# Layer 0 of a two-layer attention kernel: the widened reciprocal sums are written by ScalarE instead of VectorE

## The chip, the cores and the metric

The kernel runs on one NeuronCore of a Trainium2 chip. The core has five engines that run their own instruction queues and meet only at semaphores: TensorE (PE in the profile; its weight loads are PEld), VectorE (DVE), ScalarE (ACT), GpSimd (POOL) and SyncE (SP), which here issues the transfers. The metric is the device time of one execution in microseconds; lower is better. Three runs of the kernel before gave a median of 4869.17 us (4867.91 to 4870.14).

## The reference, cut to what matters

Two attention layers follow each other, each with a group norm ahead of it and a residual add behind it. Of layer 0 (4 heads of 64, 256 rows i of 256 positions each):

```python
q, k, v = proj(wq), proj(wk), proj(wv)
g = jax.nn.sigmoid(proj(wg_w) + wg_b.reshape(1, NH, C, 1, 1))
scores = jnp.einsum('bhcij,bhcik->bhijk', q, k) * scale + bias[:, :, None, :, :]
a = jax.nn.softmax(scores, axis=-1)
o = g * jnp.einsum('bhijk,bhcik->bhcij', a, v)
return jnp.einsum('oc,bcij->boij', wrep_w, o) + wrep_b.reshape(1, C_Z, 1, 1)
```

The softmax is divided late: the kernel weighs the values with unnormalised exponentials, and multiplies the result by the gate over the sum of the exponentials. So each row needs the reciprocal of its sums, 4 heads x 256 positions, laid out as the output is (head and channel on the partitions, position on the columns). Layer 1 has 8 heads of 32 and 128 rows, and does the same.

## The kernel before, in words

The work comes in three stages: a pass over the input for the statistics and the bias (to about 400 us), layer 0 row by row (about 400 to 2930 us), layer 1 row by row (to the end).

Each engine has its own hand-written program. `each_row` calls a function `row0` for each of the 256 rows of layer 0, with four rows in one turn of the loop. Within a row the engine goes through the heads h = 0 to 3, and works on three rows at once: `nxt`, the projections of the next row; `cur`, the scores and exponentials of this row r; `prv`, the end of row r - 1. What stands where in these functions is the order on that engine; nothing is reordered later.

The work around the change, in row r, by engine:

- TensorE (`row0`, lines 599 to 654): at h = 0 it projects q and then k of row r + 1 (L599), makes scores of head 0 (L539) and turns the probabilities of head 2 of row r - 1 (L560). At h = 1 it makes the scores of head 1, turns head 3 of row r - 1, weighs the values of the first two heads (L576, `weigh_values`), and then turns the widened reciprocals (L585, `turn_sums`), for which it waits on the semaphore `wide`. Behind that, at h = 2 and 3, stand the scores of heads 2 and 3, more turns, the second half of the weighing, the projections of g (L599) and v (L630), and the output product of row r - 1 (L636).
- VectorE (`row0`): at h = 0 the low part of q (L944), bias and running maximum of head 0 (L911, two instructions and two reads of the accumulator into `nmax`), then `invert_sums` of row r - 1: the reciprocal of 128x8 sums (L917) and a copy of it into `rwide`, 128x512, with an input that repeats each value 64 times (L919). Then the low part of k (L944), and the maxima of heads 1, 2, 3 with the gates over the sums (L927) and the gated outputs (L935) between them.
- ScalarE (`row0`): at h = 0 it copies q and k of row r + 1 out of PSUM (L766, L768), copies the turned probabilities of head 2 of row r - 1 (L748, `copy_turned`), and takes the exponentials of head 0 (L742: two of them, each with a read of its accumulator). At h = 1 it copies turned head 3 of row r - 1 and takes the exponentials of head 1; so on for h = 2, 3, with the gates (L755) at h = 3.
- GpSimd: normalises two rows at a time (`norm_pair`) and keeps the running sums for layer 1's norm (`sum_pair`, L422 to L425), which start when the second row of a pair has been written.
- SyncE: issues the transfers. None of its instructions is touched.

The reciprocals are thus made by VectorE at h = 0 of the next row, and TensorE's wait for them stands at the end of h = 1.

Of the kernel before, what the change touches and what calls it, by code (L numbers as in the profile page):

```python
# [25 lines left out]
ACT = mybir.ActivationFunctionType  # L26
# [4 lines left out]
P = 128  # L31
# [6 lines left out]
def wait(eng, sem, value):  # L38

    if isinstance(value, int) and value <= 0:  # L40
        return
    eng.wait_ge(sem, value)
# [28 lines left out]
def two_layers(nc, x, ln_w, ln_b, wq0, wk0, wv0, wg0, wb0, wg0_b, wrep, wrep_b,  # L71
               pair_bias1, wq1, wk1, wv1, wg1, wg1_b, wo1, bo1, ident, out):
    C, H, W = x.shape
    JT = W // P
    NH0 = wb0.shape[1]
    D0 = wq0.shape[1] // NH0
    NH1 = pair_bias1.shape[0]
# [16 lines left out]
    with ExitStack() as ctx:  # L94
        def sb(name, shape, dt=F32):
            return ctx.enter_context(nc.sbuf_tensor(name, shape, dt))
# [72 lines left out]
        rinv = sb("rinv", [P, 2 * NH1])  # L169
        rwide = sb("rwide", [P, JT, MT * P])  # L170
# [37 lines left out]
        S0, S1 = layer_sems(0), layer_sems(1)  # L208
# [503 lines left out]
        @block.scalar  # L712
        def _(act):

            def chunk(i, k):
                n, par = i * 4 + k, k % 2
                act.wait_ge(a_loaded[k], i * 48 + 48)
                wait(act, a_sum, n * 2)
                nc.scalar.activation(sq[:, par], xa[k], ACT.Square).then_inc(a_sq, 1)
                act.wait_ge(a_mm, n + 1)  # L720
                wait(act, a_stored[par], (i * 2 + k // 2) * 48)
                nc.scalar.activation(prod[:, par].rearrange("p (h n) -> p h n", n=BANK), psA[par],
                                     ACT.Copy).then_inc(a_out, 1)

            for k in range(4):
                chunk(0, k)
            with act.Fori(1, NCH // 4) as i:
                for k in range(4):
                    chunk(i, k)

            def sqrt_of(col, n, count):
                act.wait_ge(st_var, count)
                nc.scalar.activation(st[:, col, 0:n], st[:, col - 1, 0:n], ACT.Sqrt).then_inc(st_sqrt, 1)

            sqrt_of(1, GROUPS, 1)
            sqrt_of(5, 1, 2)
            act.wait_ge(setup_done, SETUP_OPS)

            def exponentials(S, r, h, nh, par):
                act.wait_ge(S["max"], r * nh + h + 1)  # L740
                for t in range(JT):
                    nc.scalar.activation(p_sb[:, h % 4, t, :], psS[h % 2][:, t, :], ACT.Exp,  # L742
                                         bias=nmax[:, par, 2 * h + t:2 * h + t + 1], scale=-1.0,
                                         accum_out=rsum[:, par, 2 * h + t:2 * h + t + 1]).then_inc(S["exp"], 1)

            def copy_turned(S, g, h):
                act.wait_ge(S["t"], g + 1)
                nc.scalar.activation(pT_sb[:, h], psT[h % 2], ACT.Copy).then_inc(S["pt"], 1)  # L748

            def gates(S, r, bank, par, half_bias):  # L750

                act.wait_ge(S["g"], r + 1)
                wait(act, S["gr"], r - 1)
                for m in range(MT):
                    last = nc.scalar.activation(th_sb[:, par, m, :], psJ[bank][:, m, :], ACT.Tanh,  # L755
                                                bias=half_bias[:, m:m + 1], scale=0.5)
                last.then_inc(S["ge"], 1)

            def row0(b, k, prv, cur, nxt):
                r = b * 4 + k  # L760
                par = (k + 1) % 2
                for h in range(NH0):
                    if nxt and h == 0:
                        wait(act, l0_stacked[par], (b * 2 + (k - 1) // 2 + 1) * (16 * 4 * HH0))
                        act.wait_ge(S0["q"], r + 2)
                        nc.scalar.activation(qk_sb[:, par, 0], psJ[0], ACT.Copy, scale=-SCALE0).then_inc(S0["qh"], 1)  # L766
                        act.wait_ge(S0["k"], r + 2)
                        nc.scalar.activation(qk_sb[:, par, 2], psJ[1], ACT.Copy).then_inc(S0["kh"], 1)  # L768
                    if nxt and h == 3:
                        gates(S0, r + 1, 0, par, gb0)  # L770
                    if (cur and h >= 2) or (prv and h < 2):
                        copy_turned(S0, r * NH0 + h - 2, (h - 2) % NH0)
                    if cur:
                        exponentials(S0, r, h, NH0, k % 2)

            each_row(act, H, 4, row0)

            sqrt_of(1, GROUPS, 3)

            def row1(b, k, prv, cur, nxt):  # L780
                r = b * 2 + k
                par = (k + 1) % 2
                for h in range(NH1):
                    if nxt and h == 0:
                        act.wait_ge(S1["xt"], r + 2)
                        nc.scalar.activation(xnT[:, 0], psJ[0], ACT.Copy).then_inc(S1["xh"], 1)
                    if nxt and h == 2:
                        for hh in range(HH1):
                            wait(act, l1_stacked[par][hh], (b + k) * (16 * HH1))
                        act.wait_ge(S1["q"], r + 2)  # L790
                        nc.scalar.activation(qk_sb[:, par, 0], psJ[1], ACT.Copy, scale=-SCALE1).then_inc(S1["qh"], 1)
                    if nxt and h == 3:
                        act.wait_ge(S1["k"], r + 2)
                        nc.scalar.activation(qk_sb[:, par, 2], psJ[0], ACT.Copy).then_inc(S1["kh"], 1)
                    if (cur and 2 <= h < 6) or (prv and h == 1):
                        copy_turned(S1, r * NH1 + h - 2, (h - 2) % NH1)
                    if nxt and h == 6:
                        gates(S1, r + 1, 0, par, gb1)
                    if cur:
                        exponentials(S1, r, h, NH1, k % 2)  # L800

            each_row(act, NR1, 2, row1)
# [3 lines left out]
        def _(dve):  # L806
# [87 lines left out]
            wide = [P, NH0 * JT, W]  # L894
# [19 lines left out]

            def invert_sums(S, r, nh, par):
                dve.wait_ge(S["exp"], (r + 1) * nh * 2)
                v.reciprocal(rinv[:, 0:nh * JT], rsum[:, par, 0:nh * JT]).then_inc(S["den"], 1)  # L917
                dve.wait_ge(S["den"], r + 1)
                v.tensor_copy(rwide[:].rearrange("p t (h e) -> p t h e", h=nh),  # L919
                              rinv[:, 0:nh * JT].rearrange("p (h t) -> p t h", t=JT).unsqueeze(3)  # L920
                              .to_broadcast([P, JT, nh, MT * P // nh])).then_inc(S["wide"], 1)
# [69 lines left out]
            def row1(b, k, prv, cur, nxt):  # L991
                r = b * 2 + k
                par = (k + 1) % 2
                for h in range(NH1):
                    if prv and h == 4:
                        gate_outputs(S1, r - 1)
                    if cur:
                        bias_and_max(S1, r, h, NH1, k % 2, nbias1)
                    if nxt and h == 0:
                        low_part(xnT[:, 1], xnT[:, 0], psJ[0], 1.0, S1["xh"], S1["xte"], r + 2)  # L1000
                    if (cur and h >= 6) or (prv and h == 0):
                        dve.wait_ge(S1["t"], r * NH1 + h - 1)
                        v.tensor_copy(pT_sb[:, (h - 2) % NH1], psT[h % 2]).then_inc(S1["ptv"], 1)
                    if prv and h == 1:
                        invert_sums(S1, r - 1, NH1, par)
                    if nxt and h == 2:
                        low_part(qk_sb[:, par, 1], qk_sb[:, par, 0], psJ[1], -SCALE1, S1["qh"], S1["qe"], r + 2)
                    if nxt and h == 3:
                        low_part(qk_sb[:, par, 3], qk_sb[:, par, 2], psJ[0], 1.0, S1["kh"], S1["ke"], r + 2)
                    if prv and h == 3:  # L1010
                        gates_over_sums(S1, r - 1, 2, par)
                    if nxt and h == 5:
                        copy_values(S1, r + 1, 1, par)
                    if prv and h == 7:
                        dve.wait_ge(S1["out"], r)
                        dve.wait_ge(S1["res"], r)
                        wait(dve, e_stored[par], (b - (k == 0)) * 16)
                        v.tensor_tensor(y_sb[:, par], psJ[2], r_b[:, par], ALU.add).then_inc(S1["fin"], 1)  # L1018

            each_row(dve, NR1, 2, row1)  # L1020


# [41 lines left out]
```

## Time and profile before

| | |
|---|---|
| median of three runs | 4869.17 us |
| profiled execution, its span (the page gives no other time of it) | 4874.6 us |
| PE, DVE, ACT, POOL busy over the span | 94%, 82%, 78%, 45% |
| PE busy in layer 0 (400 to 2900 us) | 97.5% |
| PE busy in layer 1 (3000 to 4800 us) | 100% |

Busy time is the time in which an engine executes. An idle stretch of an engine is put down to whatever released it. The granted clock of TensorE is 1.00 of its full 2.4 GHz in both layers. Matmuls are pipelined and their recorded ends are modelled, so the starts of matmuls are the surer marks; the text below measures a row by the start of its q projection.

### The profile page before, as it was taken

The numbers are of one execution on the slowest core, as the hardware profiler recorded it, in microseconds if no ns is written. First come the engines' busy times: TensorE is split into PE (matmuls) and PEld (weight loads), VectorE is DVE, ScalarE is ACT, GpSimd is POOL, SyncE is SP. The second block draws the span as 40 slices with busy tenths as digits, with TensorE's granted clock in tenths as the row PEclk, the third lists the DMA queues.
The fourth block names the chain that finished last, engine by engine and source line by source line (L and its number), as shares of the span: only waits on it lengthen the run. The fifth ranks groups of instructions, "written<-read, shape, count | busy, mean of one in ns | idle before, by whom it ended". The sixth has DMA issues, their size and how long they took to land.

```text
span 4874.6 us, 136268 instructions
## 1 busy us (share of the span) xinstructions
PE 4590.1 (94%) x40196; PEld 3608.2 (74%) x40196; DVE 3974.1 (82%) x12015; ACT 3814.8 (78%) x11656; POOL 2183.1 (45%) x1950
## 2 busy tenths in 40 slices
PE   4549999999999999999999998999999999999999
PEld 0007777777777777777777776888888888888887
DVE  6767888878887888878887886888888888888888
ACT  3437888888888888888888886888888888888887
POOL 3005555555555555555555543333333333333333
PEclk7769999999999999999999999999999999999999
DMA  9874444554454445554444443444434444344443
GB/s 332 323 272 126 129 131 132 133 135 131 131 132 129 130 131 132 133 135 130 132 132 129 130 118 82 106 106 105 108 104 106 106 106 108 104 106 106 106 107 92
DMA packets 492432, 648.94 MB, mean 133 GB/s; under 512 B 82672, under 2 KB 319600, under 8 KB 492400
## 3 DMA queue, kind: packets, MB, share of 16 engines
q1 hardware_dynamic: 492400, 648.55, 48.2%
q8 instruction: 16, 0.26, 0.0%
q14 instruction: 16, 0.13, 0.0%
HBM read 242.42 MB, written 70.25 MB: 64 GB/s over the span
## 4 chain that ended last, share of the span: by engine, by line
PE 85%; DVE 8%; DMA 3%; SPq 2%; issue 2%; ACT 1%; POOL 0%; DVEq 0%; POOLq 0%; ACTq 0%
PE ps L560 16%; PE ps L576 13%; PE ps L599 11%; PE ps L654 10%; PE ps L539 8%; PE ps L550 5%; PE ps L636 5%; PE ps L585 4%; DVE rwide L919 4%; PE ps L630 3%; PE ps L702 3%; PE ps L690 3%; DVE ps L911 2%; DMA p_sb<-in_ln_b_dram 1%; PE ps L507 1%
## 5 line engine op out<-in xcount | busy, mean ns | idle before, releaser
L742 ACT ACTIVATE p_sb<-ps,nmax 128x256 f32<-128x256 f32 x4096 | 1915.7, 476 | 499.2 <-DVE nmax L911 486.3
L911 DVE CUSTOM_DVE_ANT_0 ps<-ps,nbias 128x256 f32<-128x256 f32 x4096 | 1661.6, 447 | 420.2 <-PE ps L550 225.0
L560 PE MATMUL ps<-ident_sb,p_sb 128*128 128x128 f32 x8192 | 1230.0, 273 | 0.3 <-ACT p_sb L742 0.3
L748 ACT ACTIVATE pT_sb<-ps 128x512 f32<-128x512 f32 x1664 | 1004.0, 603 | 122.7 <-PE ps L560 118.4
L560 PEld LDWEIGHTS ps<-ident_sb,p_sb 128*128 128x128 f32 x8192 | 960.0, 141 | 24.6 <-ACT p_sb L742 0.9
L742 ACT ACTIVATION_READ_ACCUMULATOR p_sb<-ps,nmax 128x1 f32 x4096 | 834.6, 204 | 0.0
L576 PE MATMUL ps<-pT_sb,v_sb 128*64 128x256 f32 (+1 forms) x8192 | 829.1, 388 | 0.0
L944 DVE SCALAR_TENSOR_TENSOR qk_sb<-ps,qk_sb 128x512 f16<-128x512 f32 x768 | 528.6, 688 | 201.9 <-ACT qk_sb L766 196.0
L539 PE MATMUL ps<-stacked 128*128 128x256 f16 x4096 | 615.9, 273 | 4.1 <-DMA stacked<-qk_sb 2.8
L422 POOL TENSOR_TENSOR sqr<-x 128x512 f32<-128x512 f32 x128 | 133.0, 1039 | 1067.9 <-DVE x L976 1067.9
L911 DVE DVE_READ_ACCUMULATOR2_ANT nmax<- 128x1 f32 x4096 | 579.4, 141 | 0.0
L576 PEld LDWEIGHTS ps<-pT_sb,v_sb 128*64 128x64 f32 (+1 forms) x8192 | 355.2, 122 | 246.4 <-issue 85.6
L454 POOL TENSOR_TENSOR ya<-ya,mean_r 128x512 f32<-128x512 f32 x128 | 164.3, 1283 | 622.7 <-DMA ya<-x_dram 617.0
L539 PEld LDWEIGHTS ps<-stacked 128*128 128x128 f16 x4096 | 401.1, 98 | 46.4 <-DMA stacked<-qk_sb 3.1
L460 POOL TENSOR_TENSOR sq<-ya,bo_sb 128x512 f32<-128x512 f32 x128 | 163.5, 1277 | 553.1 <-DVE sq L1018 553.1
L550 PE MATMUL ps<-stacked 128*128 128x256 f16 x2048 | 393.8, 274 | 3.9 <-ACT p_sb L742 2.5
L755 ACT ACTIVATE th_sb<-ps,gb 128x256 f32<-128x256 f32 x768 | 325.0, 483 | 17.1 <-PE ps L654 1.0
L507 PE MATMUL ps<-ya,wb_sb 128*32 128x512 f32 x256 | 180.4, 847 | 154.7 <-DVE ya L814 153.5
L919 DVE COPY rwide<-rinv 128x512 f32<-128x512 f32 x384 | 301.9, 786 | 13.2
L585 PE MATMUL ps<-ident_sb,rwide 128*128 128x128 f32 x1536 | 240.9, 279 | 63.0 <-DVE rwide L919 63.0
L935 DVE TENSOR_TENSOR og_sb<-ps,gr_sb 128x512 f32<-128x512 f32 x384 | 265.7, 692 | 40.8 <-PE ps L576 1.0
L403 POOL TENSOR_TENSOR xln<-x_in,mean_r 128x512 f32<-128x512 f32 x128 | 162.2, 1267 | 302.1 <-DVE tall L902 292.5
(129 smaller groups left out, 8096.7 us busy)
## 6 DMA issues: line engine op xcount, KB each, us to landing
stacked<-qk_sb SPq DMA_DIRECT2D x3072, 64.0 KB, 2.0
stacked<-qk_sb SPq DMA_DIRECT2D x1024, 128.0 KB, 2.3
x_in<-in_x_dram SPq DMA_DIRECT2D x128, 256.0 KB, 3.1
w_in<-in_ln_w_dram SPq DMA_DIRECT2D x128, 256.0 KB, 3.4
b_in<-in_ln_b_dram SPq DMA_DIRECT2D x128, 256.0 KB, 3.6
x_dram<-x SPq DMA_DIRECT2D x128, 256.0 KB, 2.3
ya<-x_dram SPq DMA_DIRECT2D x128, 256.0 KB, 2.7
out_dram<-sq SPq DMA_DIRECT2D x128, 256.0 KB, 2.2
```

The costliest lines, as they stand in the source:

```text
L539: last = mm(psS[h % 2][:, t, :], stacked0[:, par, hh, 0, m, t * P:(t + 1) * P], stacked0[:, par, hh, 1 + a, m, :], start=(a == 0), stop=(a ...
L550: last = mm(psS[h % 2][:, t, :], stacked1[:, par, hh, 0, m, t * P:(t + 1) * P], stacked1[:, par, hh, 1, m, :], start=True, stop=True)
L560: last = nc.tensor.transpose(psT[h % 2][:, u, t * P:(t + 1) * P], p_sb[:, h % 4, t, u * P:(u + 1) * P], ident_sb[:])
L576: last = mm(psO[lo:lo + d, m, :], v_sb[:, par, u, h * d:(h + 1) * d], pT_sb[:, h, u, :], start=(u == 0), stop=(u == JT - 1), skip_group_ch ...
L585: last = nc.tensor.transpose(psJ[bank][:, m, t * P:(t + 1) * P], rwide[:, t, m * P:(m + 1) * P], ident_sb[:])
L599: last = mm(psJ[bank][:, m, :], w[:, a, m * P:(m + 1) * P], xr[c], start=(n == 0), stop=(n == 2))
L654: last = mm(psJ[bank][:, m, :], w[:, a, c, m * P:(m + 1) * P], xnT[:, e, c, :], start=(c + n == 0), stop=(c == MT - 1 and n == 2))
L742: nc.scalar.activation(p_sb[:, h % 4, t, :], psS[h % 2][:, t, :], ACT.Exp, bias=nmax[:, par, 2 * h + t:2 * h + t + 1], scale=-1.0, accum_o ...
L748: nc.scalar.activation(pT_sb[:, h], psT[h % 2], ACT.Copy).then_inc(S["pt"], 1)
L911: last = v.tensor_tensor_reduce(psS[h % 2][:, t, :], psS[h % 2][:, t, :], nbias[:, h, t, :], 1.0, BIG, ALU.add, ALU.min, nmax[:, par, 2 * ...
L919: v.tensor_copy(rwide[:].rearrange("p t (h e) -> p t h e", h=nh), rinv[:, 0:nh * JT].rearrange("p (h t) -> p t h", t=JT).unsqueeze(3) .to_ ...
L944: v.scalar_tensor_tensor(out=dst.rearrange("p m j -> p (m j)"), in0=src.rearrange("p m j -> p (m j)"), scalar=scale, in1=high.rearrange("p ...
```

## The change

In layer 0 the copy of the reciprocals into `rwide` leaves VectorE's `invert_sums` and becomes an activation with the function Copy on ScalarE, with the same output pattern and the same repeating input. It stands at h = 1 of row r, ahead of the copy of the turned probabilities, and waits for the reciprocal (`den`) and for TensorE's reading of the row before (`r`). VectorE's reciprocal now also waits until the widening of the row before is done (`wide`). In layer 1 the same two instructions stand where they stood, the second in a function of its own, and its reciprocal gets the same wait.

```diff
+            def widen_sums0(r):
+                act.wait_ge(S0["den"], r + 1)
+                wait(act, S0["r"], r)
+                nc.scalar.activation(rwide[:].rearrange("p t (h e) -> p t h e", h=NH0),
+                                     rinv[:, 0:NH0 * JT].rearrange("p (h t) -> p t h", t=JT).unsqueeze(3)
+                                     .to_broadcast([P, JT, NH0, D0]), ACT.Copy).then_inc(S0["wide"], 1)
...
+                    if prv and h == 1:
+                        widen_sums0(r - 1)
                     if nxt and h == 3:
                         gates(S0, r + 1, 0, par, gb0)
                     if (cur and h >= 2) or (prv and h < 2):
...
             def invert_sums(S, r, nh, par):
                 dve.wait_ge(S["exp"], (r + 1) * nh * 2)
+                wait(dve, S["wide"], r)
                 v.reciprocal(rinv[:, 0:nh * JT], rsum[:, par, 0:nh * JT]).then_inc(S["den"], 1)
+
+            def widen_sums(S, r, nh):
                 dve.wait_ge(S["den"], r + 1)
                 v.tensor_copy(rwide[:].rearrange("p t (h e) -> p t h e", h=nh),
...
                     if prv and h == 1:
                         invert_sums(S1, r - 1, NH1, par)
+                        widen_sums(S1, r - 1, NH1)
```

On ScalarE, in a row of layer 0, the rows of before stand so; `qk_sb` are the copies of q and k, `pT_sb` the turned probabilities, `p_sb` the exponentials, and what an instruction waits for stands in brackets:

```order
L766 ACTIVATE qk_sb<-ps 128x512 [waits l0_q,l0_stacked0]
L768 ACTIVATE qk_sb<-ps 128x512 [waits l0_k]
L748 ACTIVATE pT_sb<-ps 128x512 [waits l0_t]
L742 ACTIVATE p_sb,rsum<-ps,nmax 128x256 [waits l0_max]
L742 ACTIVATE p_sb,rsum<-ps,nmax 128x256
L748 ACTIVATE pT_sb<-ps 128x512 [waits l0_t]
L742 ACTIVATE p_sb,rsum<-ps,nmax 128x256 [waits l0_max]
```

Now, in the same row on ScalarE (L773 and L775 are the L766 and L768 of before):

```order
L773 ACTIVATE qk_sb<-ps 128x512 [waits l0_q,l0_stacked0]
L775 ACTIVATE qk_sb<-ps 128x512 [waits l0_k]
L748 ACTIVATE pT_sb<-ps 128x512 [waits l0_t]
L742 ACTIVATE p_sb,rsum<-ps,nmax 128x256 [waits l0_max]
L742 ACTIVATE p_sb,rsum<-ps,nmax 128x256
L753 ACTIVATE rwide<-rinv 128x512 [waits l0_r,l0_den]
L748 ACTIVATE pT_sb<-ps 128x512 [waits l0_t]
L742 ACTIVATE p_sb,rsum<-ps,nmax 128x256 [waits l0_max]
```

The widening stands behind both exponentials of head 0 and ahead of the second copy of turned probabilities.

On VectorE, before, at the head of a row:

```order
L944 SCALAR_TENSOR_TENSOR qk_sb<-ps,qk_sb 128x512 [waits l0_qh]
L911 ISA ps,nmax<-ps,nbias 128x256 [waits l0_s]
L911 ISA nmax 128x1
L911 ISA ps,nmax<-ps,nbias 128x256
L917 RECIPROCAL rinv<-rsum 128x8 [waits l0_exp]
L919 COPY rwide<-rinv 128x512 [waits l0_den]
L944 SCALAR_TENSOR_TENSOR qk_sb<-ps,qk_sb 128x512 [waits l0_kh]
L911 ISA ps,nmax<-ps,nbias 128x256 [waits l0_s]
```

And now on VectorE (L956 is the L944 of before, L920 the L911, L927 the L917):

```order
L956 SCALAR_TENSOR_TENSOR qk_sb<-ps,qk_sb 128x512 [waits l0_qh]
L920 ISA ps,nmax<-ps,nbias 128x256 [waits l0_s]
L920 ISA nmax 128x1
L920 ISA ps,nmax<-ps,nbias 128x256
L927 RECIPROCAL rinv<-rsum 128x8 [waits l0_wide,l0_exp]
L956 SCALAR_TENSOR_TENSOR qk_sb<-ps,qk_sb 128x512 [waits l0_kh]
L920 ISA ps,nmax<-ps,nbias 128x256 [waits l0_s]
```

The copy is gone, the reciprocal has one more wait, and what stood behind the copy follows the reciprocal directly. TensorE's, GpSimd's and SyncE's instructions stand as before.

## Rows read from the trace of the kernel before

**Rows 1.** The page: the span, and PE's busy time.

```profile
span 4874.6 us, 136268 instructions
...
PE 4590.1 (94%) x40196; PEld 3608.2 (74%) x40196; DVE 3974.1 (82%) x12015; ACT 3814.8 (78%) x11656; POOL 2183.1 (45%) x1950
```

**Rows 2.** Busy us by engine in a stretch: layer 0, then layer 1; granted clock behind.

```profile
400.00:2900.00 2500.00, 2438.44 (x20070) 1926.71 (x20069) 2004.56 (x6021) 2019.74 (x6023) 1398.65 (x1251) 1.00 0.50 131
...
3000.00:4800.00 1800.00, 1800.00 (x17907) 1516.81 (x17905) 1578.74 (x5325) 1528.69 (x5082) 675.10 (x605) 1.00 0.41 106
```

**Rows 3.** rwide in layer 0: ns min/median/max; who waited (us, times).

```profile
L919 DVE COPY rwide<-rinv x255: 426/430/1512, 400.3 to 2927.4; 128x512 f32<-128x512 f32 x128
...
PE ps L585: 62.5, 127
```

**Rows 4.** Timeline of PE over two rows: start us, us, what [idle before].

```profile
1503.18 0.82 PE L599 MATMUL ps<-xparts,q_parts 128*128 128x256 f16 x6
...
1506.33 1.08 PE L576 MATMUL ps<-pT_sb,v_sb 128*64 128x256 f32 x8
1507.91 0.63 PE L585 MATMUL ps<-ident_sb,rwide 128*128 128x128 f32 x4 [0.49 <-DVE rwide L919]
...
1513.41 0.82 PE L599 MATMUL ps<-xparts,q_parts 128*128 128x256 f16 x6
...
1517.58 0.65 PE L585 MATMUL ps<-ident_sb,rwide 128*128 128x128 f32 x4
...
1523.11 0.82 PE L599 MATMUL ps<-xparts,q_parts 128*128 128x256 f16 x6
```

**Rows 5.** Timeline of VectorE and GpSimd over the same two rows.

```profile
1506.20 1.27 POOL L425 TENSOR_TENSOR sum<-sum,sqr 128x512 f32<-128x512 f32 x1
1506.25 1.51 DVE L919 COPY rwide<-rinv 128x512 f32<-128x512 f32 x1
...
1514.50 1.16 POOL L415 TENSOR_TENSOR xparts<-xln,xparts 128x512 f16<-128x512 f32 x1
1516.48 0.43 DVE L919 COPY rwide<-rinv 128x512 f32<-128x512 f32 x1
...
1518.15 0.14 DVE L911 DVE_READ_ACCUMULATOR2_ANT nmax<- 128x1 f32 x1
```

**Rows 6.** Timeline of ScalarE over the same two rows.

```profile
1505.56 0.60 ACT L748 ACTIVATE pT_sb<-ps 128x512 f32<-128x512 f32 x1 [0.28 <-PE ps L560]
1506.19 0.48 ACT L742 ACTIVATE p_sb<-ps,nmax 128x256 f32<-128x256 f32 x1
...
1507.11 0.59 ACT L748 ACTIVATE pT_sb<-ps 128x512 f32<-128x512 f32 x1
...
1514.27 0.60 ACT L766 ACTIVATE qk_sb<-ps 128x512 f16<-128x512 f32 x1 [0.52 <-PE ps L599]
...
1516.43 0.47 ACT L742 ACTIVATE p_sb<-ps,nmax 128x256 f32<-128x256 f32 x1
...
1517.34 0.59 ACT L748 ACTIVATE pT_sb<-ps 128x512 f32<-128x512 f32 x1
1518.33 0.47 ACT L742 ACTIVATE p_sb<-ps,nmax 128x256 f32<-128x256 f32 x1 [0.39 <-DVE nmax L911]
```

**Rows 7.** ScalarE's groups over the run: busy us, mean ns | idle before.

```profile
L742 ACT ACTIVATE p_sb<-ps,nmax 128x256 f32<-128x256 f32 x4096 | 1915.7, 476 | 499.2 <-DVE nmax L911 486.3
L748 ACT ACTIVATE pT_sb<-ps 128x512 f32<-128x512 f32 x1664 | 1004.0, 603 | 122.7 <-PE ps L560 118.4
L742 ACT ACTIVATION_READ_ACCUMULATOR p_sb<-ps,nmax 128x1 f32 x4096 | 834.6, 204 | 0.0
...
L722 ACT ACTIVATE prod<-ps 96x1024 f32<-96x1024 f32 x64 | 65.3, 1020 | 181.2 <-PE ps L507 165.0 <-DMA bias_parts<-prod 16.1
L719 ACT ACTIVATE sq<-abuf 128x1024 f32<-128x1024 f32 x32 | 33.6, 1050 | 19.8 <-DMA abuf<-in_ln_b_dram 19.6
...
L755 ACT ACT_TABLE_LOAD x2 | 2.6, 1283 | 0.0
```

## The prediction, made before the changed kernel ran

> **What bounds the kernel now.** I read the page first: TensorE is busy for 94% of the span of 4874.6 us [rows 1]. Busy time by stretch comes next, since the stages differ: in layer 1 TensorE has no idle time at all, in layer 0 it is busy for 2438.44 of 2500 us, all at clock 1.00 [rows 2]. So layer 0 has 61.6 us of TensorE idleness to give in that stretch, layer 1 none. Who waits for `rwide` in layer 0 explains nearly all of it: TensorE's turn of the sums (L585) waited 127 times, 62.5 us together, for VectorE's copy L919 [rows 3]. The copy is made 255 times in layer 0, so it is every second row that waits; the copy's shortest time is 426 ns and its longest 1512 ns.
>
> The timelines of two neighbouring rows show both kinds. I measure from the start of the q projection. The first row starts at 1503.18, the second at 1513.41, the third at 1523.11: a long row of 10.23 us and a short one of 9.70 [rows 4]. In the long row L585 starts at 1507.91, 4.73 us in, after 0.49 us of waiting; in the short one at 1517.58, 4.17 us in, without a wait. The difference in the rows' lengths, 0.53 us, is that wait (0.49 as recorded, with modelled ends of matmuls). The reason stands on VectorE: in the long row its copy starts at 1506.25, 0.05 us after GpSimd's sum L425 (1506.20 to 1507.47), and takes 1.51 us; in the short row GpSimd's L415 has ended at 1515.66, the copy starts at 1516.48 and takes 0.43 us [rows 5]. A copy that starts beside a running GpSimd instruction ends 0.29 us after it.
>
> So layer 0 is TensorE's own work plus one wait of about 0.53 us in every second row, 128 x 0.53 = 68 us in all. That is the most the change can win.
>
> **What the change removes.** VectorE loses L919, 0.43 or 1.51 us a row. As VectorE's own time this is worth nothing: its next consumers (low part of k, the maxima of head 1) come earlier, but in the short row, where the copy takes only 0.43 us, TensorE already waits for none of them. What counts is when `rwide` is ready.
>
> **What it adds.** ScalarE's copy stands behind both exponentials of head 0. Its start can be read: it takes the place at which L748 now starts, 1507.11 in the long row and 1517.34 in the short one, both 3.93 us into the row, the exponentials having begun 3.01 and 3.02 us in [rows 6]. The reciprocal that it waits for is done before the VectorE copy starts, 3.07 us in in both rows [rows 5], so `den` is not the last. Its other wait, for TensorE's reading of the row before, lies a row back. VectorE's new wait for `wide` is for the widening of the row before, also long done; the same holds for the wait that layer 1 gets, where TensorE has no idle time to lose or win.
>
> Its duration is not in the trace: ScalarE has no instruction that reads a repeated value from SBUF. The nearest rows are the copies of 128x512 out of PSUM, 0.60 us (L748); from PSUM to SBUF 1024 columns take 1.02 us (L722), from SBUF to SBUF 1.05 us (L719), 0.03 more [rows 7]. I take 0.60 + 0.03 = 0.63 us. Bounds, however far: from below the accumulator read of one column, 0.20 us, then 256 columns at 0.48 us; from above 1024 columns at 1.05 us [rows 7]. The way from a ScalarE copy to TensorE is in the long row: L748 ends at 1506.16 [rows 6], the L576 that needs it starts at 1506.33 [rows 4], 0.17 us. No table load comes with it: the copies of function Copy already stand among the exponentials, and L755 has only two loads in the whole run [rows 7].
>
> So TensorE's L585 can start 3.93 + 0.63 + 0.17 = 4.73 us into the row. In the long row it starts at 4.73 us today: nothing is won. In the short row it starts at 4.17: it is now late by 0.56 us. GpSimd is out of the way, but the widening has moved behind 0.92 us of exponentials, and that costs in every row what GpSimd costs in every second. Each short row becomes a long one:
>
> - long rows, 128: 0
> - short rows, 128: + 0.53 us each (the difference that the wait makes in rows' lengths), + 68 us
> - sum: + 68 us, on the profiled span 4874.6 to 4942.4; the span lies 5.4 us (0.1%) above the median of 4869.17, which gives 4937 us.
>
> What queues behind the added instruction: ScalarE's second L748 and the exponentials of head 1. In the short row L748 would move from 1517.34 by at most 0.63 to 1517.97 and end at 1518.57. TensorE needs it for the second half of the weighing, which stands behind the turn of the sums, scores and a turn of head 0, all of which move later by 0.53 themselves. The exponentials of head 1 have 0.39 us of idle time ahead of them in the short row, waiting for a maximum [rows 6] that is read out at 1518.15 [rows 5] and will now come earlier. They start at most 0.24 us later than today while TensorE is 0.53 us later, and ahead of the next row's q copy ScalarE still has 0.52 us of idle time [rows 6]. I cost this at nothing; were that cover gone, it is 0.24 us x 256 = 61 us more, 4998 us.
>
> **A rule that speaks the other way.** The trace shows a copy on VectorE stretched to 1.51 us beside GpSimd [rows 5]. The Trainium skill, page "SBUF — State Buffer", section "Who interferes with whom", states that a VectorE copy of this kind and GpSimd lock each other out of a shared port pair for a whole instruction, while ScalarE has ports of its own and waits for nobody; the rows above agree with its first half, and ScalarE's copies take 0.59 to 0.60 us in both rows [rows 6], beside GpSimd or not. By that rule alone the waits would go, and the time would be 4801 us; it is the first rival below.
>
> **Rivals.**
>
> 1. Faster: the widening is ready in time, so that TensorE's wait ends instead of spreading. Place: L585. It decides on the widening's duration. Per pair of rows the change is (s - 4.17) + (s - 4.73), s being the start of L585 in the row; that is zero at s = 4.45, a duration of 4.45 - 3.93 - 0.17 = 0.35 us. Below that the kernel wins: at the 0.20 us of the shortest ScalarE row, s = 4.30, the pair gains 0.30 us, 128 times 38 us, 4831 us. For all 68 us (4801) L585 would have to be free at 4.17, with the widening done 0.07 us after the exponentials, and no row is that short. For it: the repeated input is only 8 values a partition. Against: ScalarE's copies of 512 columns take 0.59 us and more [rows 6].
> 2. No change: the duration lies near 0.35 us, 4869 us. Against: even the 256 columns of L742 take 0.48 us [rows 7].
> 3. Much slower: the repeated pattern reads slowly, as 1024 columns do, 1.05 us. Then s = 5.15, the pair loses 0.98 + 0.42 = 1.40 us, 128 times 179 us, 5048 us. For it: no row shows such an input on ScalarE. Against: the same pattern makes VectorE's copy no slower than its other instructions of 128x512.
> 4. Slower by lateness on ScalarE: the queue behind the widening runs late into the next row, as worked out above, 4998 us. For it: ScalarE is busy 81% of layer 0 [rows 2], and 87% with 0.63 us more a row of 10 us. Against: the idle times of 0.39 and 0.52 us.
>
> **How the numbers follow.** I give my forecast 0.85, the first rival 0.04, the second 0.03, the third 0.04 and the fourth 0.04. The predicted time is the forecast's, 4937 us. With a duration of 0.48 us s is 4.58, the pair loses 0.41 - 0.15 = 0.26 us, 33 us in all, 4902 us; that is the low end, rounded to 4900. At the top, 0.74 us (0.11 over the value I take, for the unknown input pattern) gives s = 4.84, 0.67 + 0.11 = 0.78 us a pair, 100 us, 4969 us, rounded to 4970. A measurement of this kernel tells a change from none at about 0.2%, some 10 us: faster than that 0.04, within it 0.03, slower 0.93.
>
> **What would show it.** In the profile of the changed kernel, in layer 0: the widening on ScalarE at 0.60 to 0.66 us in all 256 rows, starting right behind the second accumulator read of head 0; TensorE's L585 waiting for it in every row, about 256 waits of 0.5 us, 125 to 135 us together; rows of even length, about 10.2 us; TensorE's busy share in 400 to 2900 us falling from 97.5% to about 95%; no ScalarE wait for `den`; layer 1 as before. It is wrong if L585 waits in some rows only, or if TensorE waits anew at another line, the weighing or the scores.

## The result, and the profile after

The changed kernel is slower: 4932.07 us, median of four runs (4928.04 to 4934.32), against 4869.66 us for the kernel before on the same chip. The ratio is 1.0125, with a 95% interval from 1.0111 to 1.0139, or 62 us. The forecast was 4937 us.

The page of the changed kernel, its span and its busy times; they answer to [rows 1]:

```profile
span 4929.8 us, 136905 instructions
...
PE 4587.6 (93%) x40196; PEld 3606.8 (73%) x40196; DVE 3711.0 (75%) x11759; ACT 4005.6 (81%) x11912; POOL 2161.7 (44%) x1950
```

TensorE has the same work and a longer span. VectorE has lost 263 us of busy time, ScalarE has gained 191, and neither of the two numbers is the change of the time.

Busy us by engine in layer 0 and in layer 1 of the changed kernel, in the columns of [rows 2]:

```profile
400.00:2900.00 2500.00, 2387.47 (x19608) 1882.59 (x19607) 1709.94 (x5638) 2156.13 (x6127) 1349.54 (x1226) 1.00 0.49 128
...
3060.00:4860.00 1800.00, 1800.00 (x17907) 1516.49 (x17906) 1575.11 (x5323) 1528.28 (x5082) 675.92 (x605) 1.00 0.41 106
```

In layer 0 TensorE's idle time in 2500 us has grown from 61.6 to 112.5 us, and its share of busy time has gone from 97.5% to 95.5%. Layer 1 still has none.

The new writer of `rwide` and who waited for it, over the whole run; it answers to [rows 3]:

```profile
L753 ACT ACTIVATE rwide<-rinv x256: 621/623/633, 387.9 to 2984.6; 128x512 f32<-128x512 f32 x128
...
PE ps L585: 117.6, 255
```

The two durations of VectorE's copy are gone: ScalarE takes 0.62 us in all 256 rows. But TensorE waits 255 times instead of 127, 117.6 us instead of 62.5.

TensorE over a row of the changed kernel, in the columns of [rows 4]:

```profile
1506.07 0.82 PE L599 MATMUL ps<-xparts,q_parts 128*128 128x256 f16 x6
...
1510.77 0.63 PE L585 MATMUL ps<-ident_sb,rwide 128*128 128x128 f32 x4 [0.46 <-ACT rwide L753]
...
1516.27 0.82 PE L599 MATMUL ps<-xparts,q_parts 128*128 128x256 f16 x6
...
1520.97 0.63 PE L585 MATMUL ps<-ident_sb,rwide 128*128 128x128 f32 x4 [0.46 <-ACT rwide L753]
```

The row is 10.20 us long, and so is its neighbour; L585 starts 4.70 us in, in both. Before, long rows had 10.23 and 4.73, short ones 9.70 and 4.17.

ScalarE in the same row, in the columns of [rows 6]:

```profile
1509.09 0.47 ACT L742 ACTIVATE p_sb<-ps,nmax 128x256 f32<-128x256 f32 x1
...
1509.91 0.20 ACT L742 ACTIVATION_READ_ACCUMULATOR p_sb<-ps,nmax 128x1 f32 x1
1510.00 0.62 ACT L753 ACTIVATE rwide<-rinv 128x512 f32<-128x512 f32 x1
1510.52 0.59 ACT L748 ACTIVATE pT_sb<-ps 128x512 f32<-128x512 f32 x1
1510.99 0.48 ACT L742 ACTIVATE p_sb<-ps,nmax 128x256 f32<-128x256 f32 x1
...
1517.13 0.60 ACT L773 ACTIVATE qk_sb<-ps 128x512 f16<-128x512 f32 x1 [0.53 <-PE ps L599]
```

The widening starts 3.93 us into the row, right behind the exponentials of head 0, ends at 1510.62, and TensorE starts 0.15 us later. The rest of ScalarE's row is not late: the exponentials of head 1 start 4.92 us in, as they did in the short row of before (1518.33 less 1513.41, [rows 4, 6]), and the next copy of q still has 0.53 us of idle time ahead of it.

### The profile page after: what moved, and what is told of

It reads as the page before. It is cut to its first block, busy times and chain, and to the rows that moved or that the text cites. A ratio compares the mean times of both kernels' runs of the same rounds, so it can differ in the third digit from the quotient of the medians.

```text
span 4929.8 us, 136905 instructions
## 1 busy us (share of the span) xinstructions
PE 4587.6 (93%) x40196; PEld 3606.8 (73%) x40196; DVE 3711.0 (75%) x11759; ACT 4005.6 (81%) x11912; POOL 2161.7 (44%) x1950
## 4 chain that ended last, share of the span: by engine, by line
PE 82%; ACT 7%; issue 3%; DMA 3%; DVE 2%; SPq 2%; POOL 0%; ACTq 0%; DVEq 0%; POOLq 0%
PE ps L560 16%; PE ps L599 11%; PE ps L576 10%; PE ps L654 10%; PE ps L539 9%; PE ps L550 5%; PE ps L636 4%; PE ps L585 4%; ACT p_sb L742 4%; PE ps L630 3%; PE ps L702 3%; PE ps L690 3%; ACT rwide L753 3%; DMA abuf<-in_ln_b_dram 1%; DMA p_sb<-in_ln_b_dram 1%
## 5 line engine op out<-in xcount | busy, mean ns | idle before, releaser
L920 DVE CUSTOM_DVE_ANT_0 ps<-ps,nbias 128x256 f32<-128x256 f32 x4096 | 1658.8, 446 | 749.1 <-PE ps L539 522.2
L956 DVE SCALAR_TENSOR_TENSOR qk_sb<-ps,qk_sb 128x512 f16<-128x512 f32 x768 | 517.0, 673 | 201.2 <-ACT qk_sb L773 195.3
L422 POOL TENSOR_TENSOR sqr<-x 128x512 f32<-128x512 f32 x128 | 133.0, 1039 | 1149.9 <-DVE x L988 1149.9
L920 DVE DVE_READ_ACCUMULATOR2_ANT nmax<- 128x1 f32 x4096 | 573.8, 140 | 0.0
L585 PE MATMUL ps<-ident_sb,rwide 128*128 128x128 f32 x1536 | 237.7, 277 | 118.0 <-ACT rwide L753 117.6
L585 PEld LDWEIGHTS ps<-ident_sb,rwide 128*128 128x128 f32 x1536 | 167.1, 140 | 227.1 <-issue 226.3
```

Source lines behind the costliest of these rows:

```text
L585: last = nc.tensor.transpose(psJ[bank][:, m, t * P:(t + 1) * P], rwide[:, t, m * P:(m + 1) * P], ident_sb[:])
L920: last = v.tensor_tensor_reduce(psS[h % 2][:, t, :], psS[h % 2][:, t, :], nbias[:, h, t, :], 1.0, BIG, ALU.add, ALU.min, nmax[:, par, 2 * ...
L956: v.scalar_tensor_tensor(out=dst.rearrange("p m j -> p (m j)"), in0=src.rearrange("p m j -> p (m j)"), scalar=scale, in1=high.rearrange("p ...
```

## Experiments

The theory: TensorE waits because the widening stands behind head 0's exponentials on ScalarE, and before, because GpSimd held VectorE's copy in every second row. The rivals: it is ScalarE's added work; it is the way from the reciprocal; it is a fixed cost; the long copy of before has another cause. Every ratio below is to the kernel before as measured again beside the run: its median was 4876.96 us beside four of the runs and 4874.31 us beside the other four. So ratios compare across runs, and times only roughly.

**The widening earlier on ScalarE.** In the changed kernel the reciprocal moves ahead of the low part of q, and the widening to h = 0.

```diff
 # VectorE
+                    if prv and h == 0:
+                        invert_sums(S0, r - 1, NH0, par)
                     if nxt and h == 0:
                         low_part(qk_sb[:, par, 1], qk_sb[:, par, 0], psJ[0], ...)
...
-                    if prv and h == 0:
-                        invert_sums(S0, r - 1, NH0, par)
...
 # ScalarE, behind the copies of q and k
-                    if prv and h == 1:
+                    if prv and h == 0:
                         widen_sums0(r - 1)
```

> From the changed kernel: the reciprocal moved ahead of the low part of q on VectorE, the widening on ScalarE moved to h = 0, behind the copy of k and ahead of the first copy of turned probabilities. Theory (place: TensorE waits because the widening stands behind head 0's exponentials): rwide is ready about 2.7 us into a row, well before the 4.17 us at which TensorE wants it, so its wait at the turn of the sums goes in all rows; rows of 9.70 us, 256 x 0.50 us less than the changed kernel: 4800 to 4808 us. Rival (load: ScalarE's 0.62 us more work a row is what costs): ScalarE does the same work, so the time stays near 4932 us.

Measured: 4810.13 us, ratio 0.9862 (0.9846 to 0.9879). Layer 0 by engine, and a row on TensorE and ScalarE:

```profile
400.00:2800.00 2400.00, 2400.00 (x19798) 1900.46 (x19796) 1749.77 (x5693) 2134.88 (x6185) 1362.53 (x1234) 1.00 0.51 135
...
1505.53 0.82 PE L599 MATMUL ps<-xparts,q_parts 128*128 128x256 f16 x6
...
1507.54 0.62 ACT L753 ACTIVATE rwide<-rinv 128x512 f32<-128x512 f32 x1
...
1509.70 0.66 PE L585 MATMUL ps<-ident_sb,rwide 128*128 128x128 f32 x4
...
1515.23 0.82 PE L599 MATMUL ps<-xparts,q_parts 128*128 128x256 f16 x6
```

The widening is the same 0.62 us on the same engine, done 2.63 us into the row; L585 starts 4.17 us in without a wait, the row is 9.70 us long, and TensorE has no idle time left in layer 0. The theory holds and the load does not explain the loss: 128 us lie between two places of one instruction (1.0125 less 0.9862, of about 4870). The reciprocal was moved too; moved alone, it changes nothing, as a run below shows.

**The widening a second time, unused.** The kernel before keeps VectorE's copy, and ScalarE makes a spare widening where the change put it.

```diff
+            def spare_widen0(r):
+                act.wait_ge(S0["den"], r + 1)
+                nc.scalar.activation(sum0[:, 0, 0:MT * P * JT]..., rinv[...]..., ACT.Copy).then_inc(S0["xh"], 1)
...
+                    if prv and h == 1:
+                        spare_widen0(r - 1)
...
+                if S is S0:
+                    wait(dve, S0["xh"], r)
```

> From the kernel before, with VectorE's copy kept as it is: ScalarE does the same widening once more, at the place where the change put it, into a spare buffer that nobody reads; VectorE's reciprocal also waits for the spare one of the row before. Theory (place): ScalarE's idle times cover its 0.52 us a row, TensorE waits in every second row as before, 4869 us within 8. Rival (load): ScalarE's added work delays what is behind it, 4900 us or more.

Measured: 4875.06 us, ratio 0.9996 (0.9986 to 1.0006), no change. VectorE's copy and TensorE's wait for it, 400 to 2880 us, and the spare widening in one row:

```profile
L929 DVE COPY rwide<-rinv x249: 426/429/1520, 403.7 to 2875.3; 128x512 f32<-128x512 f32 x125
...
PE ps L585: 61.0, 124
...
1506.56 0.82 PE L599 MATMUL ps<-xparts,q_parts 128*128 128x256 f16 x6
...
1510.48 0.62 ACT L752 ACTIVATE sum<-rinv 128x512 f32<-128x512 f32 x1
```

VectorE's copy and TensorE's wait are as in [rows 3], and the spare widening starts 3.92 us into the row, where the change has its own. ScalarE's added 0.62 us a row costs nothing as load; this is the cover that the prediction counted on.

**Twice in a row.** In the changed kernel the widening is preceded by one into a spare buffer.

```diff
                 wait(act, S0["r"], r)
+                nc.scalar.activation(sum0[:, 0, 0:MT * P * JT]..., rinv[...]..., ACT.Copy).then_inc(S0["xh"], 1)
                 nc.scalar.activation(rwide[:]..., rinv[...]..., ACT.Copy).then_inc(S0["wide"], 1)
...
 # VectorE, ahead of the reciprocal
+                if S is S0:
+                    wait(dve, S0["xh"], r)
```

> From the changed kernel: ScalarE widens twice in a row at the same place, first into a spare buffer, then into rwide. Theory (place): rwide is ready one issue interval of ScalarE later, about 0.52 us, TensorE waits about 0.98 us in every row, 256 x 0.52 = 133 us more: 5055 to 5075 us. Rival (the wait is set by something else than the end of the widening, so that one more instruction is covered in part): less than 60 us more, under 4990 us.

Measured: 5066.62 us, ratio 1.0393 (1.0375 to 1.0410). A row on TensorE:

```profile
1502.54 0.82 PE L599 MATMUL ps<-xparts,q_parts 128*128 128x256 f16 x6
...
1507.75 0.63 PE L585 MATMUL ps<-ident_sb,rwide 128*128 128x128 f32 x4 [0.98 <-ACT rwide L756]
```

L585 starts 5.21 us in, 0.51 later than in the changed kernel, and the time is 131 us longer (1.0393 less 1.0125): 256 rows by 0.51.

**A quarter of the columns.** In the changed kernel ScalarE writes 128 of the 512 columns; the kernel leaves out the other three quarters, which hold ones, so only its time can be read.

```diff
+            nc.gpsimd.memset(rwide[:], 1.0).then_inc(consts_set, 1)
...
-                nc.scalar.activation(rwide[:].rearrange("p t (h e) -> p t h e", h=NH0),
+                nc.scalar.activation(rwide[:].rearrange("p t (h e) -> p t h e", h=NH0)[:, :, :, 0:D0 // 4],
                                      rinv[:, 0:NH0 * JT].rearrange("p (h t) -> p t h", t=JT).unsqueeze(3)
-                                     .to_broadcast([P, JT, NH0, D0]), ACT.Copy).then_inc(S0["wide"], 1)
+                                     .to_broadcast([P, JT, NH0, D0 // 4]), ACT.Copy).then_inc(S0["wide"], 1)
```

> From the changed kernel, with three quarters of the widening left out (the rest of rwide holds ones): ScalarE writes 128 of the 512 columns at the same place. Theory (the wait follows the widening's end, one for one): it takes about 0.30 us instead of 0.62, TensorE's turn of the sums starts about 4.38 us into a row, waits 0.14 to 0.2 us in every row, 256 x 0.32 = 82 us less than the changed kernel: 0.995 to 0.998 of the kernel before, past the break-even of 0.35 us. Rival (a fixed cost of ScalarE's turn, not the columns, makes the wait): over 1.002 of the kernel before.

Measured: 4854.02 us, ratio 0.9960 (0.9946 to 0.9974). The widening, TensorE over a row, and layer 0 by engine:

```profile
L754 ACT ACTIVATE rwide<-rinv x242: 302/303/306, 408.4 to 2790.3; 128x128 f32<-128x128 f32 x121
...
1501.49 0.82 PE L600 MATMUL ps<-xparts,q_parts 128*128 128x256 f16 x6
...
1504.64 1.08 PE L577 MATMUL ps<-pT_sb,v_sb 128*64 128x256 f32 x8
1505.87 0.63 PE L586 MATMUL ps<-ident_sb,rwide 128*128 128x128 f32 x4
...
1511.38 0.82 PE L600 MATMUL ps<-xparts,q_parts 128*128 128x256 f16 x6
...
400.00:2800.00 2400.00, 2365.54 (x19430) 1865.41 (x19430) 1696.47 (x5586) 2060.99 (x6070) 1337.89 (x1213) 1.00 0.50 133
```

It takes 0.30 us, the turn of the sums starts 4.38 us in, and the row is 9.89 us long. The kernel has crossed to the faster side of the one before, as the break-even at a duration of 0.35 us asked. The wait is there as expected, though no wait is printed beside L586: L577 ends at 1505.72 and L586 starts at 1505.87, 0.15 us later, and over layer 0 TensorE is idle for 34.5 of 2400 us, 0.14 us for each of the 242 rows in that stretch. By its length the row is 0.19 us over the 9.70 us of a row without a wait; the recorded waits fall about 0.04 us short of the rows' lengths in the other kernels too; the ends of matmuls are modelled.

**Only the reciprocal earlier.** The first edit of the early widening alone: the reciprocal ahead of the low part of q, the widening left at h = 1.

```diff
+                    if prv and h == 0:
+                        invert_sums(S0, r - 1, NH0, par)
                     if nxt and h == 0:
                         low_part(qk_sb[:, par, 1], qk_sb[:, par, 0], psJ[0], ...)
...
-                    if prv and h == 0:
-                        invert_sums(S0, r - 1, NH0, par)
```

> From the changed kernel: only VectorE's reciprocal is moved, ahead of the low part of q; ScalarE's widening stays behind the exponentials of head 0. Theory (the widening waits for its turn on ScalarE, not for the reciprocal): nothing changes, TensorE waits 0.46 us in every row, 1.0125 of the kernel before within 0.002. Rival (the way from VectorE's reciprocal to ScalarE is part of the wait): the wait shrinks, under 1.008 of the kernel before.

Measured: 4940.22 us, ratio 1.0138 (1.0121 to 1.0155), no different from the changed kernel. The timeline of one row:

```profile
1500.61 0.19 DVE L927 RECIPROCAL rinv<-rsum 128x8 f32<-128x8 f32 x1
...
1503.72 0.62 ACT L753 ACTIVATE rwide<-rinv 128x512 f32<-128x512 f32 x1
...
1504.48 0.63 PE L585 MATMUL ps<-ident_sb,rwide 128*128 128x128 f32 x4 [0.47 <-ACT rwide L753]
```

The reciprocal is ready 2.9 us ahead of the widening, and nothing follows from it. ScalarE's order sets the widening's start.

**The reciprocal straight into the wide buffer.** From the kernel before: VectorE's reciprocal itself writes the 512 columns of `rwide`, and the copy is left out; the place stays.

```diff
-                        invert_sums(S0, r - 1, NH0, par)
+                        widen_reciprocals0(r - 1, par)
...
+                v.reciprocal(rwide[:].rearrange("p t (h e) -> p t h e", h=NH0),
+                             rsum[...].unsqueeze(3).to_broadcast([P, JT, NH0, MT * P // NH0])
+                             ).then_inc(S0["wide"], 1)
```

> From the kernel before: in layer 0 VectorE's reciprocal writes rwide directly from the repeated sums (128x512), and the copy is left out; ScalarE and the place are as before. Theory (before, every second row waited because the fast SBUF copy was held beside a running GpSimd instruction): a reciprocal of 512 columns is not held, takes 0.5 to 0.8 us in all rows, is ready at most 3.85 us into the row, TensorE does not wait: 4800 to 4808 us. Rival (VectorE is held beside GpSimd whatever it does from SBUF to SBUF): it shows two durations again, TensorE waits in every second row, 4865 to 4900 us.

Measured: 5712.58 us, ratio 1.1714 (1.1695 to 1.1734); both expected times missed. The reciprocal, and TensorE behind it:

```profile
L925 DVE RECIPROCAL rwide<-rsum x256: 3345/3349/3353, 391.2 to 3763.6; 128x512 f32<-128x512 f32 x128
...
1507.28 0.97 PE L585 MATMUL ps<-ident_sb,rwide 128*128 128x128 f32 x4 [2.10 <-DVE rwide L925]
1508.04 1.06 PE L539 MATMUL ps<-stacked 128*128 128x256 f16 x4
```

A reciprocal of 512 columns takes 3.35 us, not 0.5 to 0.8. Its duration is the same in all rows, whether GpSimd is at work beside it (as beside the one that starts at 1503.79) or not (beside the one at 1517.25), so it is not held. But that answers the question on the copy only from the side; the next two runs ask it directly.

**GpSimd kept away.** The kernel before, with two waits on GpSimd and nothing else.

```diff
                 wait(pool, S0["fin"], p * 2 + 2)
+                if not (isinstance(p, int) and p == NP - 1):
+                    wait(pool, S0["wide"], p * 2 + 3)
                 wait(pool, S0["sstep"], p * 3)
...
                 pool.wait_ge(S0["nstep"], p * 5 + 3)
+                wait(pool, S0["wide"], p * 2 - 2)
                 nc.gpsimd.tensor_tensor(xln[:, par], xln[:, par], b_in[:, par], ALU.add)...
```

> From the kernel before, VectorE, ScalarE and TensorE untouched: GpSimd alone gets two waits, so that none of its instructions runs while VectorE copies: its sums of a pair start only after the copy of the long row, and the last addition of the norm only after the copy of the short row. Theory (the long copy is a copy held by GpSimd's running instruction, and that is the whole of TensorE's wait): all 256 copies take 0.43 us, TensorE's wait at the turn of the sums goes, 0.985 to 0.988 of the kernel before, as with the early widening on ScalarE. Rival (the copy is long for what else goes on in every second row, transfers or the store of a pair): it stays at 1.5 us in every second row, 0.998 to 1.003.

Measured: 4805.93 us, ratio 0.9863 (0.9847 to 0.9880). VectorE's copies, a row's copy with GpSimd's next instruction, and layer 0 by engine:

```profile
L922 DVE COPY rwide<-rinv x247: 426/428/429, 407.1 to 2793.3; 128x512 f32<-128x512 f32 x124
...
1503.17 0.43 DVE L922 COPY rwide<-rinv 128x512 f32<-128x512 f32 x1
...
1503.75 1.28 POOL L410 TENSOR_TENSOR xln<-xln,b_in 128x512 f32<-128x512 f32 x1 [1.56 <-DVE rwide L922]
...
400.00:2800.00 2400.00, 2400.00 (x19793) 1900.49 (x19794) 1844.33 (x5939) 2035.79 (x5941) 1364.88 (x1238) 1.00 0.51 135
```

Every copy takes 0.43 us, and TensorE's idle time in layer 0 is gone. So the long copy of before was a copy held by GpSimd, and that was the whole of the wait. The Trainium skill, page "SBUF — State Buffer", section "Who interferes with whom", states the mechanism: GpSimd and a VectorE copy in one of its two-port modes lock each other out of a shared port pair, for the whole of the instruction that was issued first. The copies of 0.43 us here and of 1.51 us in [rows 5] agree.

**VectorE, both early.** The kernel before, with the reciprocal and the copy ahead of the low part of q.

```diff
+                    if prv and h == 0:
+                        invert_sums(S0, r - 1, NH0, par)
                     if nxt and h == 0:
                         low_part(qk_sb[:, par, 1], qk_sb[:, par, 0], psJ[0], ...)
...
-                    if prv and h == 0:
-                        invert_sums(S0, r - 1, NH0, par)
```

> From the kernel before: reciprocal and copy both stay on VectorE, and both move ahead of the low part of q. Theory (VectorE's copy is held beside whatever GpSimd instruction runs): at the new place it starts beside L422 or L415 and ends 0.2 to 0.4 us after that instruction, over 0.9 us in most rows; the low part of q, head 0's maximum and its exponentials are late by 0.6 to 1.0 us, and TensorE's wait moves from the turn of the sums to the scores of head 2, which need those exponentials; little is won, 0.990 to 1.003 of the kernel before. Rival (the early place alone is what counts, on whichever engine): TensorE waits nowhere in layer 0, 0.985 to 0.988.

Measured: 4810.22 us, ratio 0.9873 (0.9856 to 0.9889). My theory of this run fell and its rival held. The copies, and the two rows of a pair on VectorE and GpSimd:

```profile
L919 DVE COPY rwide<-rinv x247: 426/426/880, 408.4 to 2794.6; 128x512 f32<-128x512 f32 x124
...
1504.79 0.62 POOL L412 TENSOR_SCALAR xparts<-xln 128x512 f16<-128x512 f32 x1 [0.20 <-POOL xln L409]
...
1505.02 0.67 DVE L919 COPY rwide<-rinv 128x512 f32<-128x512 f32 x1
...
1514.23 0.43 DVE L919 COPY rwide<-rinv 128x512 f32<-128x512 f32 x1
...
1514.25 1.30 POOL L422 TENSOR_TENSOR sqr<-x 128x512 f32<-128x512 f32 x1 [7.55 <-DVE x L976]
```

I had the copy start just behind L422; it starts 0.02 us ahead of it, and it is L422 that is held, 1.30 us instead of the 1.04 that it takes in the kernel before. By the recorded times part of a held instruction is covered: L422 ends 0.89 us after the copy, 0.15 less than it takes alone, as the copy of [rows 5] ended 0.29 us after L425, 0.14 less than it takes alone. In the other row the copy meets the short L412 and loses 0.24 us; with the reciprocal starting later as well in that row, the low part of q behind the copy starts 1.85 us into the row instead of 1.49, and TensorE waits nowhere all the same. So the place is enough on either engine.

## Why the prediction was right, step by step

- **What bounds layer 0: right.** TensorE's own work plus one wait. Three different edits that take the wait away end at 0.9862, 0.9873 and 0.9863 of the kernel before, 62 to 67 us, against 68 us foreseen as the most that could be won, and in each TensorE's record has no idle time left.
- **Where the widening starts: right.** 3.93 us in, in the changed kernel too, behind the exponentials and not behind the reciprocal, which the run with the reciprocal alone moved confirms.
- **Its duration: right.** 0.63 foreseen from copies of plain input, 0.62 measured; the repeated input costs nothing extra.
- **The sum: right in kind, too large by a tenth.** The term was 0.53 us for each short row and nothing for each long one, 68 us; 62 us were measured. The way from ScalarE to TensorE was sized at 0.17 us and measured 0.15, and with the duration L585 starts at 4.70 instead of 4.73: short rows lose 0.50 us, long rows gain 0.03, 128 x 0.47 = 60 us. In the two profiles the first and the last q projection of layer 0 lie 59 us further apart than before.
- **The sign to look for: partly missed.** I foresaw 125 to 135 us of recorded waits at L585; it was 117.6 us in 255 waits of 0.46. I had added up 0.5 us a row, where the record, with its modelled ends, gave 0.49 even for the long row of 0.53. The rest of the sign came: TensorE's idle time of 112.5 us in 2500 is 0.46 us for each of the 245 rows, so it waits at no other line, and ScalarE has no recorded wait for the reciprocal.
- **What queues behind: right.** The spare widening costs nothing, no copy of q or exponential became late.
- **The rivals.** The first rival's cause is real: GpSimd held the copy, and its time, 4801 us, is about what the three runs without a wait reach (4802 to 4808 us by their ratios). It failed here because ScalarE was given the copy at a place where TensorE has to wait as long. The break-even at a duration of 0.35 us lies between the 0.30 us that won 0.4% and the 0.62 us that lost 1.25%. The wait follows the end of the widening nearly one for one: with that end at 4.23, 4.55 and 5.07 us into the row, L585 starts at 4.38, 4.70 and 5.21 (in the run with a quarter of the columns its line is L586).

## What to carry to other kernels

Before an operation is given to another engine, look at what stands ahead of it in that engine's order: freeing it from a contention of 1.08 us in every second row did not pay for standing behind 0.92 us of other work in every row. The reader's wait followed the time at which its input was ready, not who made it or how long. Where a copy takes two durations, look first on the engine that it may collide with: two waits on GpSimd, busy for 45% of the span, cured it here with no change to the busier engines.

## What the runs showed of the hardware that I had not expected

- VectorE's reciprocal goes by the column: 0.20 us for 8 columns and 3.35 us for 512, 6.25 ns a column, against 0.43 us for copying 512. The repeated input is not the reason: in the kernel before, reciprocals of 16 columns (layer 1) and of 32 (the statistics) read plain inputs and take 0.25 and 0.35 us, on the same line.
- Behind a wait of 2.10 us in every row TensorE ran slower for a while: in that run the scores at 1508.04 took 1.06 us instead of 0.60. The granted clock was 1.00 from 1504 to 1506 us, before and into the wait, 0.50 from 1508 to 1510, which is the lower level of 1.2 GHz, and 1.00 again from 1512 to 1514, at 2.4 GHz; over layer 0 it was 0.89:

```profile
400.00:2800.00 2400.00, 2020.08 (x14494) 1521.43 (x14493) 1833.18 (x4168) 1487.58 (x4350) 991.04 (x900) 0.89 0.37 99
```

  With 0.98 us of waiting in every row, in the run that widens twice, it stayed at 1.00.
